# Combine weights by broadcast DMAs from a DRAM scratch instead of selection matmuls, with silu written back to its PSUM bank

## The chip, the cores and the metric

The kernel runs on one core of a Trainium2 chip. The metric is the device time of one execution in microseconds. TensorE is called PE, VectorE DVE, ScalarE ACT, GpSimd POOL, and SyncE SP; SP issues nearly all DMAs.

## The reference

One block of a gated cross-attention model, on 4 batches of 256 tokens with 128 features. The first half is cross-attention over 1601 context rows; the second half, which this change touches, is a mixture of experts with 16 experts of 64 hidden units, and one shared expert of 128:

```python
weights, idx = _gate(x, w_gate)          # sigmoid scores, best 2 of 4 groups, top 4 experts, normalized
combine = (jax.nn.one_hot(idx, E) * weights[..., None]).sum(1)          # [tokens, 16]
g = jax.nn.silu(jnp.einsum('th,efh->tef', x, w1_e))
u = jnp.einsum('th,efh->tef', x, w3_e)
routed = jnp.einsum('tef,ehf,te->th', g * u, w2_e, combine)
shared = _swiglu(x, w1_s, w3_s, w2_s)    # (silu(x @ w1.T) * (x @ w3.T)) @ w2.T
x = x + jnp.tanh(g_ffn[0]) * (routed + shared)
```

## The kernel before, in words

Each of the five engines runs its own list of instructions in the order in which the code writes it, and they meet only through semaphores. Nothing reorders them.

The attention runs over 4 batches, two query tiles of 128 tokens each. Its tail (`attend(3)`, L998, `residual(3)`, L688, for the last batch) overlaps the first FFN steps.

The FFN works on two halves of 512 tokens (`HALVES`), with features or hidden units on the partitions and tokens along the row. A half has nine steps (`FT`): step 0 of a half is the shared expert, steps 1 to 8 take two experts each (2 x 64 hidden units fill 128 partitions). Over both halves the steps are numbered 0 to 17, so 0 and 9 are shared and 16 are routed. One step is:

- `up(i)`, PE: two products into PSUM banks, `h1[i % 2]` and then `h3[i % 2]`. Each is three fp32r matmuls of 128x512 (L915, L916, L917: high and low parts of weights and tokens).
- `silu_of(i)`, ACT (L522): silu of `h1` into SBUF.
- `spread_weights(i)`, PE (L1074, routed steps only): one matmul of a 0/1 selection matrix `sel` with the transposed combine weights `combT`, which puts each expert's weight for each token on that expert's 64 partitions, in a PSUM bank `spread[i % 2]`.
- `gate(i)`, DVE (L814, shared L811): silu times `h3`. `combine(i)`, DVE (L824): that times `spread`, which gives `z`.
- `z_high(i)`, ACT (L528), and POOL (L422): split `z` into a high and a low fp32r part.
- `down(i)`, PE (L1094, L1095, L1097): three matmuls into the half's output bank. PE does it three steps late (`LAG`), so its list in the loop is up(i), spread(i), down(i-3), up(i+1) and so on. The last two steps use one fp32 product instead (L1089).

Two waits in `up(i)` matter: the product into `h1[i % 2]` waits until silu(i-2) has read the bank, and the product into `h3[i % 2]` waits until gate(i-2) has. The DVE also computes the routing of each half in four parts (`router(h, 0..3)`, L732 to L781), which leaves `comb`; PE transposes it (`turn_comb(h)`, L1038, four 128x128 blocks per half), and ACT moves it to SBUF (`move_comb(h)`, L532). The router of the first half runs at the end of the attention, that of the second inside steps 3 to 5. `finish(h)` (L834) adds the result to the residual, and SP stores it (L354).

Of the kernel before, what the change touches and what calls it, by code (L numbers as in the profile page):

```python
# [29 lines left out]
P = 128  # L30
# [50 lines left out]
def build(nc, x, ctxT, ctxN, ctxTail, wq, wk, wvT, wgT, w1T, w3T, w2T, g_xattn, g_ffn, outT):  # L81
    with ExitStack() as stack:
# [54 lines left out]
        comb = sb("comb", [P, HTILES, P])  # L137
        combT = sb("combT", [P, TOKENS], F32R)
        sel = sb("sel", [P, EXPERTS * HIDDEN], F32R)
# [21 lines left out]
        gated = [early[:, k * BANK:(k + 1) * BANK] for k in (2, 3)]  # L161
        z = [early[:, k * BANK:(k + 1) * BANK] for k in (4, 5)] + [cT[:, 0, 0:BANK]]
        out_sb = xnT
        sel_raw = xn[:, :, :].rearrange("p a b -> p (a b)")
# [9 lines left out]
        spread = [ps_t[:, 0, :], ps_t[:, 1, :]]  # L174
# [13 lines left out]
        s_sel = sem("s_sel")  # L188
# [48 lines left out]
        s_spread = sem("s_spread")  # L237
# [7 lines left out]
        l_out = sem("l_out")  # L245

# [61 lines left out]

        def pieces(i):
# [8 lines left out]
        def _(sp):  # L318
# [31 lines left out]
            sp.dma_start(w_raw[:, 0, :], w2T).then_inc(l_w[2], 16)  # L350
            for n in range(PIECES * HALVES):
# [7 lines left out]
        def _(pool):  # L359
# [36 lines left out]
            for c in range(NCH):  # L396
                cT_low(2, c)

            sel3 = sel_raw.rearrange("p (e f) -> p e f", f=HIDDEN)
            pool.wait_ge(s_xT, NGROUP)  # L400
            nc.gpsimd.memset(sel_raw, 0.0).then_inc(s_fill, 1)
            pool.wait_ge(s_fill, 3)
            nc.gpsimd.affine_select(out=sel3, in_=sel3, compare_op=ALU.not_equal, fill=1.0, base=0,
                                    pattern=[[-1, EXPERTS], [0, HIDDEN]], channel_multiplier=1).then_inc(s_fill, 1)
            pool.wait_ge(s_fill, 4)
            nc.gpsimd.affine_select(out=sel3, in_=sel3, compare_op=ALU.not_equal, fill=1.0, base=-EXPERTS,
                                    pattern=[[-1, EXPERTS], [0, HIDDEN]], channel_multiplier=1).then_inc(s_fill, 1)
# [21 lines left out]
        def _(act):  # L429
# [85 lines left out]
            def silu_of(i):  # L515
# [58 lines left out]
            move_pair(first + 3)  # L574
            silu_of(1)
# [6 lines left out]
            move_comb(0)  # L582
            for i in range(2, STEPS):
# [11 lines left out]
                if i == FT:  # L595
                    move_comb(1)
# [3 lines left out]
        def _(dve):  # L600
# [124 lines left out]
            def router(h, part):  # L725
# [45 lines left out]
                if part == 3:  # L771
# [29 lines left out]
            def gate(i):  # L801
# [5 lines left out]
                dve.wait_ge(s_h3, i + 1)  # L807
                for n, m in enumerate(pieces(i)):
# [29 lines left out]
            for b in range(BATCHES):  # L838
                for qt in range(QT):
# [381 lines left out]
```

## Time and profile before

| | us |
|---|---|
| median of 3 runs | 121.32 (121.27 to 121.38) |
| the profiled execution | 121.14 |
| its span, first to last instruction | 119.4 |
| PE busy in the span | 111.5 (93%) |
| DVE busy | 86.1 (72%) |
| ACT busy | 67.3 (56%) |
| POOL busy | 50.5 (42%) |
| mean granted PE clock | 0.997 of full speed |

The profile covers one execution, whose own time is 1.7 us more than its span (start and end around the instructions). Times within the trace are counted from the start of the span. A row of a timeline gives start, duration, engine, source line, operation, output and inputs, and in brackets the idle time of the engine just before it with what ended it. A matmul's row shows about 0.39 us although the next starts 0.23 us later, because matmuls are pipelined: the distance between starts is what one costs.

### The profile page before, as it was taken

The numbers are of one execution on the slowest core, as the hardware profiler recorded it, in microseconds if no ns is written. First come the engines' busy times: TensorE is split into PE (matmuls) and PEld (weight loads), VectorE is DVE, ScalarE is ACT, GpSimd is POOL, SyncE is SP. The second block draws the span as 40 slices with busy tenths as digits, with TensorE's granted clock in tenths as the row PEclk, the third lists the DMA queues.
The fourth block names the chain that finished last, engine by engine and source line by source line (L and its number), as shares of the span: only waits on it lengthen the run. The fifth ranks groups of instructions, "written<-read, shape, count | busy, mean of one in ns | idle before, by whom it ended". The sixth has DMA issues, their size and how long they took to land.

```text
span 119.4 us, 1923 instructions
## 1 busy us (share of the span) xinstructions
PE 111.5 (93%) x578; PEld 93.0 (78%) x578; DVE 86.1 (72%) x255; ACT 67.3 (56%) x148; POOL 50.5 (42%) x51
## 2 busy tenths in 40 slices
PE   5959989999999999999989999999899999999990
PEld 5839977969989999899869798788568878888850
DVE  3478978827759958596999973899999626964452
ACT  4263999578189652937582543898145566435300
POOL 2240731299945708130045240246246927565400
PEclk9999999999999999999999999999999999999998
DMA  2999699960024000000000000000000000110002
GB/s 71 333 359 290 259 416 419 408 253 38 0 29 171 5 0 0 0 0 0 5 0 0 0 3 0 0 0 5 0 0 0 3 0 3 38 50 0 5 3 88
DMA packets 4067, 9.71 MB, mean 81 GB/s; under 512 B 852, under 2 KB 2520, under 8 KB 4056
## 3 DMA queue, kind: packets, MB, share of 16 engines
q1 hardware_dynamic: 3768, 9.45, 21.6%
q10 hardware_dynamic: 288, 0.13, 0.4%
q8 instruction: 5, 0.08, 0.3%
q14 instruction: 6, 0.05, 0.1%
HBM read 9.06 MB, written 0.52 MB: 80 GB/s over the span
## 4 chain that ended last, share of the span: by engine, by line
PE 62%; DVE 16%; DMA 13%; issue 3%; ACT 2%; POOL 2%; DVEq 0%; ACTq 0%; SPq 0%
PE ps_x L985 14%; DMA cT<-in_ctxT 10%; PE ps_s L915 8%; PE ps_s L917 8%; PE ps_s L916 8%; PE ps_x L969 7%; PE ps_x L1074 2%; DMA x_sb<-in_x 2%; PE ps_x L1094 2%; PE ps_x L1095 2%; PE ps_x L1097 2%; DVE probs L814 2%; POOL rstd L369 2%; PE ps_x L998 2%; PE ps_x L1089 1%
## 5 line engine op out<-in xcount | busy, mean ns | idle before, releaser
L985 PE MATMUL ps_x<-pT,cN 128*128 128x256 f32 (+1 forms) x104 | 26.9, 381 | 0.1
L422 POOL TENSOR_TENSOR z_lo<-probs,z_hi 128x512 fp32r<-128x512 f32 x11 | 14.3, 1299 | 13.3 <-ACT z_hi L528 13.3
L985 PEld LDWEIGHTS ps_x<-pT,cN 128*128 128x128 f32 (+1 forms) x104 | 17.7, 190 | 1.8 <-issue 0.5
L814 DVE TENSOR_TENSOR probs<-probs,ps_s 128x512 f32<-128x512 f32 (+1 forms) x17 | 11.0, 655 | 8.4 <-PE ps_s L917 5.2
L657 DVE TENSOR_REDUCE chunk_max<-ps_s 128x1 f32<-128x800 f32 (+2 forms) x21 | 14.2, 708 | 3.7 <-PE ps_s L917 3.7
L969 PE MATMUL ps_x<-ident,probs 128*128 128x128 f32 (+1 forms) x104 | 16.1, 274 | 0.5 <-ACT probs L458 0.5
L522 ACT ACTIVATE probs<-ps_s 128x512 f32<-128x512 f32 (+1 forms) x19 | 10.8, 575 | 9.3 <-PE ps_s L917 9.1
L915 PE MATMUL ps_s<-yT_hi,w_hi 128*128 128x512 f32 x36 | 14.8, 411 | 1.1 <-DVE probs L814 0.7
L369 POOL TENSOR_TENSOR rstd<-vareps,neghalf 128x2 f32<-128x2 f32 (+1 forms) x7 | 6.3, 895 | 21.3 <-DVE vareps L625 21.2
L470 ACT COPY pT<-ps_x 128x512 f32<-128x512 f32 x16 | 9.4, 585 | 9.9 <-PE ps_x L969 9.6
L969 PEld LDWEIGHTS ps_x<-ident,probs 128*128 128x128 f32 (+1 forms) x104 | 12.7, 142 | 2.8 <-ACT probs L458 0.8
L458 ACT ACTIVATE probs<-ps_s,neg_max 128x800 f32<-128x800 f32 (+2 forms) x21 | 14.6, 710 | 0.1
L379 POOL TENSOR_TENSOR cT_lo<-cT,cT_hi 128x800 fp32r<-128x800 f32 (+2 forms) x9 | 10.6, 1199 | 9.1 <-ACT cT_hi L438 9.1
L917 PE MATMUL ps_s<-yT_hi,w_lo 128*128 128x512 f32 x36 | 14.3, 396 | 0.0
L916 PE MATMUL ps_s<-yT_lo,w_hi 128*128 128x512 f32 x36 | 14.2, 394 | 0.0
L387 POOL TENSOR_TENSOR w_lo<-w_raw,w_hi 128x384 fp32r<-128x384 f32 x9 | 8.8, 1001 | 12.6 <-DVE w_hi L652 12.6
L915 PE MATMUL ps_s<-cT_hi,q_hi 128*128 128x400 f32 (+1 forms) x28 | 11.3, 404 | 0.1
L916 PE MATMUL ps_s<-cT_lo,q_hi 128*128 128x400 f32 (+1 forms) x28 | 9.7, 345 | 0.0
L917 PE MATMUL ps_s<-cT_hi,q_lo 128*128 128x400 f32 (+1 forms) x28 | 9.7, 345 | 0.0
L915 PEld LDWEIGHTS ps_s<-yT_hi,w_hi 128*128 128x128 f32 x36 | 6.8, 188 | 3.6 <-DVE probs L814 1.6
L528 ACT CAST z_hi<-probs 128x512 fp32r<-128x512 f32 x11 | 6.8, 617 | 4.5 <-DVE probs L824 4.5
L674 DVE COPY pT<-ps_x 128x512 f32<-128x512 f32 (+1 forms) x12 | 7.1, 599 | 2.7 <-PE ps_x L969 2.6
(127 smaller groups left out, 214.6 us busy)
## 6 DMA issues: line engine op xcount, KB each, us to landing
cN<-in_ctxN SPq DMA_DIRECT2D x4, 768.0 KB
cT<-in_ctxT SPq DMA_DIRECT2D x3, 800.5 KB, 10.6
w_raw<-in_w1T SPq DMA_DIRECT2D x1, 576.0 KB, 10.8
w_raw<-in_w3T SPq DMA_DIRECT2D x1, 576.0 KB, 11.7
w_raw<-in_w2T SPq DMA_DIRECT2D x1, 576.0 KB, 3.8
out_T<-xnT SPq DMA_DIRECT2D x4, 128.0 KB, 1.8
cT<-in_ctxT SPq DMA_DIRECT2D x1, 400.0 KB, 3.7
x_sb<-in_x SPq DMA_DIRECT2D x2, 128.0 KB, 3.3
```

Of the source, the lines that this page charges most:

```text
L379: nc.gpsimd.tensor_tensor(cT_lo[:, b % 2, a:e], cT[:, b % 2, a:e], cT_hi[:, b % 2, a:e].bitcast(F32), ALU.subtract).then_inc(s_cTlo, 1)
L422: nc.gpsimd.tensor_tensor(z_lo[:, k, :], z[i % Z_RING], z_hi[:, k, :].bitcast(F32), ALU.subtract).then_inc(s_zlo, 1)
L458: nc.scalar.activation(probs[:, b % 2, qt, a:e].rearrange("p (k w) -> p k w", k=banks), chunk_scores(s, c), ACT.Exp, bias=neg_max[:, s:s + 1],
L470: nc.scalar.copy(pT[0:r, g % PT_RING, 0:w], ps_t[0:r, g % 2, 0:w]).then_inc(s_pT["act"], 1)
L522: nc.scalar.activation(silu[i % 2][:, m], h1[i % 2][:, m], ACT.Silu).then_inc(s_silu, 1)
L657: nc.vector.tensor_reduce(chunk_max[:, s, c:c + 1], chunk_scores(s, c), AX.XY, ALU.max).then_inc(s_cmax, 1)
L814: nc.vector.tensor_tensor(gated[i % 2][:, m], silu[i % 2][:, m], h3[i % 2][:, m], ALU.mult).then_inc(s_gated, 1)
L915: nc.tensor.matmul(out, lh, rh, start=True, stop=False)
L916: nc.tensor.matmul(out, lh, rl, start=False, stop=False)
L917: return nc.tensor.matmul(out, ll, rh, start=False, stop=True)
L969: ins = nc.tensor.transpose(ps_t[0:rows(t), g % 2, o:o + P], probs[:, b % 2, qt, t * P:t * P + rows(t)], ident[:, :])
L985: ins = nc.tensor.matmul(ps_o[:, 0:SEQ], cN[0:r, b, t * D:(t + 1) * D], pT[0:r, g % PT_RING, n * SEQ:(n + 1) * SEQ], start=(t == 0), stop= ...
```

## The change

The selection matrix, its building on POOL and its cast on DVE go, and so do all 16 selection matmuls. The combine weights of a half are now 64 rows (expert, tile) by 128 tokens: one PE transpose instead of four, one small ACT copy, one DMA of 32 KB to a DRAM scratch `comb_rows`. From there SP issues 16 DMAs a half, two per routed step, each of which reads one expert's 512 weights and writes them to 64 partitions (128 KB written) of SBUF rooms that the attention no longer needs (`cT_hi`, `cT_lo`, `cN`). `move_comb(0)` on ACT and `turn_comb(0)` on PE come earlier, and so do parts 2 and 3 of the first router on DVE.

In a routed step the silu is written back into its own PSUM bank `h1` (all but the last step), `gate(i)` is now silu times weights, and `combine(i)` is that times `h3`. So the bank `h1[i % 2]` comes free only with gate(i), and `h3[i % 2]` only with combine(i).

```diff
+            for h in range(HALVES):
+                sp.wait_ge(s_combT_sb, h + 1)
+                sp.dma_start(comb_rows[h], combT[:, h, :]).then_inc(l_rows[h], 16)
+                if h == 0:
+                    sp.wait_ge(s_score, NCH * TILES)
+                else:
+                    sp.wait_ge(s_pv, PAIRS * BATCHES)
+                sp.wait_ge(l_rows[h], 16)
+                rows_of = comb_rows[h].rearrange("(e t) p -> e (t p)", t=HTILES)
+                for i in range(FT * h + 1, FT * (h + 1)):
+                    for k in range(2):
+                        e = 2 * (i % FT - 1) + k
+                        sp.dma_start(spread_bank(i).bitcast(F32)[k * HIDDEN:(k + 1) * HIDDEN, :],
+                                     rows_of[e:e + 1, :].broadcast_to([HIDDEN, HTOK])
+                                     ).then_inc(l_weights[routed_steps(i) - 1], 16)
...
-            nc.gpsimd.memset(sel_raw, 0.0).then_inc(s_fill, 1)
...
-                if i >= 2:
-                    act.wait_ge(s_z, i - 1)
+                if i == STEPS - 1:
+                    act.wait_ge(s_z, FT + 1)
                 for m in pieces(i):
-                    nc.scalar.activation(silu[i % 2][:, m], h1[i % 2][:, m], ACT.Silu).then_inc(s_silu, 1)
+                    out = h1[i % 2] if in_place(i) else silu[i % 2]
+                    nc.scalar.activation(out[:, m], h1[i % 2][:, m], ACT.Silu).then_inc(s_silu, 1)
...
-                nc.scalar.copy(combT[:, h * HTOK:(h + 1) * HTOK], ps_t[:, 0, :]).then_inc(s_combT_sb, 1)
+                nc.scalar.copy(combT[:, h, :], combT_at[h]).then_inc(s_combT_sb, 1)
...
-                if i == FT:
+                if i == FT - 1:
                     move_comb(1)
...
-                dve.wait_ge(s_h3, i + 1)
+                if is_shared(i):
+                    dve.wait_ge(s_h3, i + 1)
+                else:
+                    dve.wait_ge(l_weights[routed_steps(i) - 1], 32)
...
-                        nc.vector.tensor_tensor(gated[i % 2][:, m], silu[i % 2][:, m], h3[i % 2][:, m],
+                        src = h1[i % 2] if in_place(i) else silu[i % 2]
+                        nc.vector.tensor_tensor(half_z[i % 2][:, m], src[:, m], spread_bank(i).bitcast(F32)[:, m],
                                                 ALU.mult).then_inc(s_gated, 1)
...
-                    dve.wait_ge(s_spread, routed_steps(i))
-                    nc.vector.tensor_tensor(z[i % Z_RING][:, m], gated[i % 2][:, m], spread[i % 2][:, m],
+                    dve.wait_ge(s_h3, i + 1)
+                    nc.vector.tensor_tensor(z[i % Z_RING][:, m], half_z[i % 2][:, m], h3[i % 2][:, m],
                                             ALU.mult).then_inc(s_z, 1)
...
             def up(i):
-                if i >= 2:
+                if i >= 2 and is_shared(i - 2):
                     pe.wait_ge(s_silu, i - 1)
+                elif i >= 2:
+                    pe.wait_ge(s_gated, routed_steps(i - 2))
...
+                if i == 1:
+                    pe.wait_ge(s_combT_sb, 1)
+                if i >= 2:
                     pe.wait_ge(s_z, i - 1)
-                elif i >= 2:
-                    pe.wait_ge(s_gated, routed_steps(i - 2))
...
-                if i == FT + 1:
-                    turn_comb(1)
-                elif i < STEPS - 1:
-                    spread_weights(i)
                 if i == TURN_Y3:
                     turn_y(3)
                 down(i - LAG)
-                if i == FT + 1:
-                    spread_weights(i)
+                if i == FT - 1:
+                    turn_comb(1)
```

How the lists of the engines move. First PE around the transpose of the second half's weights, before: the end of up(10), `turn_comb(1)`, down(7), the selection matmul of step 10, and the start of up(11).

```order
L917 MATMUL ps_s<-yT_hi,w_lo 128x512
L1038 MATMUL ps_x<-ident,comb 128x128 x4
L1094 MATMUL ps_x<-z_hi,w_hi 128x512
L1095 MATMUL ps_x<-z_hi,w_lo 128x512
L1097 MATMUL ps_x<-z_lo,w_hi 128x512
L1074 MATMUL ps_x<-combT,sel 128x512
L915 MATMUL ps_s<-yT_hi,w_hi 128x512
L916 MATMUL ps_s<-yT_lo,w_hi 128x512
```

The same transpose in the changed kernel stands between down(5) and up(9):

```order
L1090 MATMUL ps_x<-z_hi,w_hi 128x512
L1091 MATMUL ps_x<-z_hi,w_lo 128x512
L1093 MATMUL ps_x<-z_lo,w_hi 128x512
L1048 MATMUL ps_x<-ident,comb 64x128
L930 MATMUL ps_s<-yT_hi,w_hi 128x512
L931 MATMUL ps_s<-yT_lo,w_hi 128x512
```

So it moved two steps ahead and is one block instead of four, and no selection matmul stands in the steps any more.

Second, DVE between the last low part of the attention's tokens and `gate(0)`, before (a wide cast of `w_hi`, the sums of the attention, router part 2, a copy, `gate(0)`):

```order
L707 TENSOR_TENSOR yT_lo<-ps_x,yT_hi 128x256
L652 CAST w_hi<-w_raw 128x1152
L680 TENSOR_REDUCE row_sum<-chunk_sum 128x2
L681 RECIPROCAL inv_sum<-row_sum 128x2
L680 TENSOR_REDUCE row_sum<-chunk_sum 128x2
L681 RECIPROCAL inv_sum<-row_sum 128x2
L763 MAX r_top<-r_masked 128x8 x4
L765 TENSOR_REDUCE r_wsum<-r_top 128x4
L766 COPY r_top<-r_masked 128x4x4
L767 TENSOR_SCALAR r_wsum<-r_wsum 128x4
L769 MATCH_REPLACE r_rest<-r_top,r_masked 128x20 x4
L674 COPY pT<-ps_x 128x512
```

and in the changed kernel:

```order
L785 MATCH_REPLACE r_rest<-r_top,r_masked 128x20 x4
L789 RECIPROCAL r_winv<-r_wsum 128x4
L790 TENSOR_TENSOR r_w<-r_masked,r_rest 128x64
L794 TENSOR_TENSOR comb<-r_w,r_winv 128x4x16
L698 TENSOR_REDUCE row_sum<-chunk_sum 128x2
L699 RECIPROCAL inv_sum<-row_sum 128x2
L698 TENSOR_REDUCE row_sum<-chunk_sum 128x2
L699 RECIPROCAL inv_sum<-row_sum 128x2
L692 COPY pT<-ps_x 128x512
L670 CAST w_hi<-w_raw 128x1152
```

Parts 2 and 3 of the router now come first, with `comb` after three operations instead of five, and the wide cast stands behind the copy.

Third, SP, from the last load of weights on:

```order
L361 DMA w_raw<-in_w2T 128x1152
L364 DMA comb_rows<-combT 64x128
L374 DMA cT_hi<-comb_rows 64x512 x12
L374 DMA cT_lo<-comb_rows 64x512 x4
L364 DMA comb_rows<-combT 64x128
L374 DMA cN<-comb_rows 64x512 x16
L380 DMA out_T<-xnT 128x256 x4
```

Before, the four stores of `out_T` followed the load of `w_raw` directly; 34 DMAs have come between.

## Rows read from the trace of the kernel before

**Rows 1.** The page: busy time of each engine (share of the span), instructions.

```profile
PE 111.5 (93%) x578; PEld 93.0 (78%) x578; DVE 86.1 (72%) x255; ACT 67.3 (56%) x148; POOL 50.5 (42%) x51
```

**Rows 2.** Busy time by stretch: us, then busy us (x instructions) of each engine, clock.

```profile
74.00:93.70 19.70, 18.96 (x84) 14.26 (x83) 18.50 (x60) 12.36 (x23) 9.13 (x8) 1.00 0.00 1
93.70:114.30 20.60, 20.60 (x91) 16.43 (x90) 11.76 (x20) 9.68 (x19) 11.06 (x9) 1.00 0.04 14
```

**Rows 3.** Timeline of PE at step 7, which waits for DVE.

```profile
87.15 0.39 PE L915 MATMUL ps_s<-yT_hi,w_hi 128*128 128x512 f32 x1
...
88.16 0.50 PE L915 MATMUL ps_s<-yT_hi,w_hi 128*128 128x512 f32 x1 [0.15 <-DVE probs L814]
...
88.98 0.47 PE L1074 MATMUL ps_x<-combT,sel 128*128 128x512 f32 x1
89.29 0.39 PE L1094 MATMUL ps_x<-z_hi,w_hi 128*128 128x512 f32 x1
```

**Rows 4.** Timeline of PE in steps 10 to 13.

```profile
95.74 0.60 PE L1038 MATMUL ps_x<-ident,comb 128*128 128x128 f32 x4
96.10 0.47 PE L1094 MATMUL ps_x<-z_hi,w_hi 128*128 128x512 f32 x1
...
97.02 0.50 PE L1074 MATMUL ps_x<-combT,sel 128*128 128x512 f32 x1
...
101.08 0.40 PE L1074 MATMUL ps_x<-combT,sel 128*128 128x512 f32 x1
101.31 0.40 PE L1094 MATMUL ps_x<-z_hi,w_hi 128*128 128x512 f32 x1
...
102.01 0.39 PE L915 MATMUL ps_s<-yT_hi,w_hi 128*128 128x512 f32 x1
...
104.33 0.39 PE L915 MATMUL ps_s<-yT_hi,w_hi 128*128 128x512 f32 x1
```

**Rows 5.** Timeline of DVE: steps 5 and 6, two router parts.

```profile
79.27 0.88 DVE L735 TENSOR_TENSOR r_pair<-r_sig 128x32 f32<-128x32 f32 x1
80.07 0.18 DVE L736 TENSOR_TENSOR r_pair<-r_sig 128x32 f32<-128x32 f32 x1
...
87.42 0.69 DVE L814 TENSOR_TENSOR probs<-probs,ps_s 128x512 f32<-128x512 f32 x1
88.14 0.69 DVE L824 TENSOR_TENSOR cT<-probs,ps_x 128x512 f32<-128x512 f32 x1
...
89.21 0.22 DVE L780 TENSOR_TENSOR r_w<-r_w,r_winv 128x64 f32<-128x64 f32 x1
89.46 0.23 DVE L781 TENSOR_TENSOR comb<-r_w,comb 128x64 f32<-128x64 f32 x1
89.64 0.69 DVE L814 TENSOR_TENSOR probs<-probs,ps_s 128x512 f32<-128x512 f32 x1
```

**Rows 6.** Timelines at attend(3): PE, ACT, DVE.

```profile
72.74 0.60 PE L1038 MATMUL ps_x<-ident,comb 128*128 128x128 f32 x4
73.36 0.71 PE L998 MATMUL ps_x<-wv_sb,oT 128*128 128x128 f32 x4
...
72.94 0.37 ACT L476 COPY oT<-ps_x 128x256 f32<-128x256 f32 x1 [2.01 <-PE ps_x L985]
...
71.45 0.67 DVE L814 TENSOR_TENSOR probs<-probs,ps_s 128x512 f32<-128x512 f32 x1
74.11 0.61 DVE L688 SCALAR_TENSOR_TENSOR x<-ps_x,inv_sum,x_sb 128x128 f32<-128x128 f32 x2 [1.99 <-PE ps_x L998]
```

**Rows 7.** DMA issues: KB each, us from issue to landing.

```profile
w_raw<-in_w2T SPq DMA_DIRECT2D x1, 576.0 KB, 3.8
out_T<-xnT SPq DMA_DIRECT2D x4, 128.0 KB, 1.8
wk_sb<-in_wk ACTq DMA_DIRECT2D x1, 64.0 KB, 3.9
wg<-in_wgT SPq DMA_DIRECT2D x1, 8.0 KB, 10.0
```

**Rows 8.** Busy time around the load of w2T; DMA share and GB/s stand last.

```profile
34.20:38.20 4.00, 4.00 (x25) 3.83 (x26) 3.07 (x8) 4.00 (x11) 1.22 (x1) 1.00 0.49 150
```

**Rows 9.** Timeline of SP: two issues, one behind the other.

```profile
2.18 0.91 SPq L325 DMA_DIRECT2D cT<-in_ctxT  x2
3.12 0.43 SPq L328 DMA_DIRECT2D cT<-in_ctxT  x1
```

**Rows 10.** ACT's moves and POOL's split in the FFN.

```profile
93.77 0.62 ACT L528 CAST z_hi<-cT 128x512 fp32r<-128x512 f32 x1
96.38 0.59 ACT L532 CAST combT<-ps_x 128x512 fp32r<-128x512 f32 x1 [1.99 <-PE ps_x L1038]
...
102.90 0.60 ACT L522 ACTIVATE probs<-ps_s 128x512 f32<-128x512 f32 x1 [1.22 <-PE ps_s L917]
...
104.08 1.30 POOL L422 TENSOR_TENSOR z_lo<-probs,z_hi 128x512 fp32r<-128x512 f32 x1 [1.03 <-ACT z_hi L528]
```

More of the change, by code:

```diff
@@ L136, in build @@
         expneg = sb("expneg", [P, HTILES, EXPERTS])
-        comb = sb("comb", [P, HTILES, P])
-        combT = sb("combT", [P, TOKENS], F32R)
-        sel = sb("sel", [P, EXPERTS * HIDDEN], F32R)
+        comb = sb("comb", [P, EXPERTS, HTILES])
+        combT = sb("combT", [EXPERTS * HTILES, HALVES, P])
         z_hi = sb("z_hi", [P, SPLIT_RING, BANK], F32R)
@@ L160, in build @@
         silu = [early[:, k * BANK:(k + 1) * BANK] for k in (0, 1)]
-        gated = [early[:, k * BANK:(k + 1) * BANK] for k in (2, 3)]
+        half_z = [early[:, k * BANK:(k + 1) * BANK] for k in (2, 3)]
         z = [early[:, k * BANK:(k + 1) * BANK] for k in (4, 5)] + [cT[:, 0, 0:BANK]]
         out_sb = xnT
-        sel_raw = xn[:, :, :].rearrange("p a b -> p (a b)")
+        comb_rows = nc.dram_tensor("comb_rows", (HALVES, EXPERTS * HTILES, P), F32).ap()
+        free = [t[:, :, :].rearrange("p a b -> p (a b)") for t in (cT_hi, cT_lo, cN)]
+        free_banks = [(f, k) for f in free[0:2] for k in range(6)][0:FT - 1] + [(free[2], k) for k in range(FT - 1)]
         ps_s = stack.enter_context(nc.psum_tensor("ps_s", [P, 4, BANK], F32))
@@ L173, in build @@
         h3 = [ps_s[:, 2, :], ps_s[:, 3, :]]
-        spread = [ps_t[:, 0, :], ps_t[:, 1, :]]
+        combT_at = [ps_s[0:EXPERTS * HTILES, 3, 0:P], ps_t[0:EXPERTS * HTILES, 0, 0:P]]
         acc = [ps_o, ps_m]
@@ L245, in build @@
         l_out = sem("l_out")
+        l_rows = [sem(f"l_rows{k}") for k in range(HALVES)]
+        l_weights = [sem(f"l_weights{k}") for k in range(STEPS - HALVES)]
         group_tiles = (range(0, QT), range(QT, 2 * QT), range(2 * QT, TILES))
@@ L307, in routed_steps, with spread_bank, in_place @@
             return i + 1 - (i // FT + 1)
+        def spread_bank(i):
+            f, k = free_banks[routed_steps(i) - 1]
+            return f[:, k * BANK:(k + 1) * BANK]
+        def in_place(i):
+            return not is_shared(i) and i < STEPS - 1
         def pieces(i):
@@ L871, in _ @@
                         norm_x(2)
-                    if qt == 1 and b >= 1:
+                    if qt == 1 and 1 <= b < BATCHES - 1:
                         w_high(b - 1)
-                    if b == 3 and qt == 0:
-                        dve.wait_ge(s_fill, 5)
-                        nc.vector.tensor_copy(sel[:, :], sel_raw).then_inc(s_sel, 1)
             first = PAIRS * (BATCHES - 1)
+            router(0, 2)
+            router(0, 3)
             attention_sum(2)
             attention_sum(3)
-            router(0, 2)
             move_pair(first + 2)
+            w_high(2)
             gate(0)
             residual(2)
-            router(0, 3)
             norm_y(2)
@@ L1032, in turn_comb @@
                 pe.wait_ge(s_comb, h + 1)
-                if h == 0:
-                    pair_moved(pe, PAIRS * BATCHES - 2)
-                else:
-                    pe.wait_ge(s_z, FT)
-                for t in range(HTILES):
-                    ins = nc.tensor.transpose(ps_t[:, 0, t * P:(t + 1) * P], comb[:, t, :], ident[:, :])
-                ins.then_inc(s_combT, 1)
+                nc.tensor.transpose(combT_at[h], comb[:].rearrange("p e t -> p (e t)"), ident[:, :]).then_inc(s_combT, 1)
             def up(i):
@@ L1048, in up @@
                     pe.wait_ge(s_yTlo, QT)
-                if i >= 2:
+                if i >= 2 and is_shared(i - 2):
                     pe.wait_ge(s_silu, i - 1)
+                elif i >= 2:
+                    pe.wait_ge(s_gated, routed_steps(i - 2))
                 product(h1[i % 2], (w_hi[:, 0, w_tile(i)], w_lo[:, 0, w_tile(i)],
                                     yT_hi[:, tok], yT_lo[:, tok])).then_inc(s_h1, 1)
-                if i >= 2 and is_shared(i - 2):
+                if i == 3:
+                    logits(3)
+                if i == 1:
+                    pe.wait_ge(s_combT_sb, 1)
+                if i >= 2:
                     pe.wait_ge(s_z, i - 1)
-                elif i >= 2:
-                    pe.wait_ge(s_gated, routed_steps(i - 2))
-                if i == STEPS - 1:
-                    spread_weights(i)
                 product(h3[i % 2], (w_hi[:, 1, w_tile(i)], w_lo[:, 1, w_tile(i)],
                                     yT_hi[:, tok], yT_lo[:, tok])).then_inc(s_h3, 1)
-            def spread_weights(i):
-                if is_shared(i):
-                    return
-                h = i // FT
-                pe.wait_ge(s_combT_sb, h + 1)
-                if i == 1:
-                    pe.wait_ge(s_sel, 1)
-                if i == 1:
-                    pair_moved(pe, PAIRS * BATCHES - i)
-                elif i > 2:
-                    pe.wait_ge(s_z, i - 1)
-                nc.tensor.matmul(spread[i % 2], sel[:, w_tile(i)], combT[:, h * HTOK:(h + 1) * HTOK],
-                                 start=True, stop=True).then_inc(s_spread, 1)
             def down(i):
@@ L1154, in _ @@
             unit(first + 3)
+            turn_comb(0)
             up(1)
@@ L1163, in _ @@
             weigh(first + 6)
-            turn_comb(0)
             attend(3)
```

24 lines of the change are left out of this document (3 added, 21 removed).

## The prediction

> **What bounds the kernel now.** I read the busy times first, then stretches, then single waits. Over the span PE is busy for 93% [rows 1], and the granted clock of both stretches below is 1.00, the level of 2.4 GHz [rows 2], so what ends the kernel is PE or what makes PE wait. The FFN splits in two stretches [rows 2]. From 93.7 to 114.3 us PE is busy for 20.60 of 20.60 us and DVE for 11.76: PE alone sets the pace. From 74.0 to 93.7 us PE is busy for 18.96 of 19.70 and DVE for 18.50: DVE carries the second half's router there, and the reader is to see in the timeline of step 7 [rows 3] that PE has run ahead (the product into h1 at 87.15) and then waits for DVE before the product into h3 at 88.16. That instant is where the two stretches meet: gate(5) on DVE ends at 87.42 + 0.69 = 88.11 [rows 5], and from 88.16 on PE never waits again for more than a tenth. So a saving of PE work counts only behind that instant; ahead of it PE would only wait longer for DVE.
>
> **What the change takes from PE.** A step in the second stretch takes 104.33 - 102.01 = 2.32 us [rows 4] for ten matmuls, and the selection matmul in it 101.31 - 101.08 = 0.23. Sixteen of them go, 3.7 us in all. Ahead of the meeting point stand those of steps 1 to 6; behind it those of step 7, step 8 and steps 10 to 17, ten of them: -2.3 us. Two of these were dearer than 0.23: the one at 88.98 took 0.31, and the one at 97.02 stood 0.15 idle for ACT's copy of combT and took 0.1 more to start [rows 3, 4]: -0.3 more. turn_comb(1), four blocks, took 96.10 - 95.74 = 0.36 [rows 4]; one block of the same kind is a quarter, 0.1: -0.3. Sum: -2.9.
>
> **What it gives back.** The bank h1 now comes free with gate(i-2), not with silu(i-2), and h3 with combine(i-2), not gate(i-2). In the second stretch that costs nothing: PE needs 9 x 0.23 = 2.1 us a step, DVE two operations of 0.7 (1.4 us), ACT two of 0.6 (1.2), POOL one of 1.3 [rows 5, 10]; all fit below 2.1. At the meeting point it costs once. The product into h1 of step 7, which before was done ahead of the wait, now stands behind gate(5): PE has three matmuls more to do after 88.1, +0.7. The silu in PSUM I take at its old 0.6, and gate and combine at their old 0.69: each still reads one operand from PSUM and one from SBUF. ACT has 0.9 us a step to spare, so even a silu half as long again moves nothing.
>
> **The first half's part.** turn_comb(0) stood in front of attend(3), from 72.74 on, while ACT copied oT from 72.94 to 73.31, which attend(3) needs; attend(3) began at 73.36 [rows 6]. Without it PE waits for that copy instead, so nothing is gained, and since one block (0.1) now stands earlier, everything from here is 0.1 late: +0.1. This is the piece of the chain that starts DVE's full stretch (residual(3) at 74.11). On DVE the fewer router operations of half 1 (two of 0.22, near 89.3 [rows 5]) come after gate(5), and DVE then has the time anyway. The sel cast on DVE and three POOL operations go from a part of the attention where PE was fed without them: 0. Starting again after a wait costs PE about 0.1, and there will be one or two more such waits: +0.1. Sum: -2.9 + 0.7 + 0.1 + 0.1 = -2.0.
>
> **The DMA chain, which must be hidden.** It is new: ACT copy, 32 KB to DRAM, a wait on SP, two broadcasts for the first step. No row shows a broadcast of this size. Lower bound: a 128 KB store landed 1.8 us after issue [rows 7]. A large load, 576 KB, landed after 3.8 us, and in that time the DMA engines were busy for 0.49 x 4.0 = 2.0 us [rows 8]; so some 1.8 us is fixed, and 128 KB adds 2.0 x 128/576 = 0.45: 2.3. Upper bound: 3.9 for 64 KB when other loads were under way, 10.0 for 8 KB in the thick of the loads [rows 7]; the latter I exclude, since the DMA engines are idle in the FFN (share 0.00 and 0.04 [rows 2]). I take 1.8 for the store and 2.3 for a broadcast. SP issues one every 0.47 us (3.12 less 2.18, halved [rows 9]), so the pair for a step is there 1.8 + 0.5 + 2.3 = 4.6 us after the ACT copy, and later pairs follow every 0.95 us, against 2.1 us in which PE uses one.
>
> Second half, counted in the changed kernel: gate(5) ends at 88.2 (0.1 late). DVE then does combine(5), the last router part (0.5), and two operations each for steps 6 and 7: 88.2 + 0.7 + 0.5 + 2.8 = 92.2. ACT does z_high(7), 0.6, and then the copy of combT, at most 0.6 [rows 10] and for a quarter of the columns nearer 0.3: 93.2. The pair for step 10 is there at 97.8, gate(10) ends at 98.5. Who waits: behind gate(10) on DVE is all later work, and on PE up(12), which begins at 88.2 + 5 x 2.1 + 0.1 = 98.8. So there are 0.3 us to spare, and the cost is 0. If that cover is gone, each us of delay is a us of PE time, since PE never catches up. First half: the copy follows turn_comb(0) at about 66.1, the pair is there at 70.7. gate(1) stood at 71.45 and residual(3), queued behind it, at 74.11 [rows 6]; gate(1) may end up to 74.1, so 2.7 us to spare. The 34 issues on SP end about 103, before the store of half 0 asks for them to end (it waits for finish(0), near there); the last stores are behind nothing.
>
> Here a page speaks against the change. The Trainium skill, "DMA: Bandwidth & Descriptors", section "Anatomy of one DMA — SWDGE (gpsimd) path", gives about 2.0 us fixed per DMA plus bytes/436e3, and warns that the completion can take surprisingly long when the target is HBM. That is for another queue than SP's. By it, as an estimate, the chain is 2.1 + 0.5 + 2.3 = 4.9 us, which would just use up the cover; the trace's own store to HBM, at 1.8 with 128 KB, does not show the surprise.
>
> **The sum.** The profiled execution took 121.14 (span 119.4), 0.2 below the median. It gets 119.1; against the median of 121.32, 119.3.
>
> **Rivals.**
> 1. *The weights of the second half come late, but not ruinously.* With 3.9 us for the broadcast instead of 2.3 the pair lands at 99.4, 1.3 beyond the end of the cover: -2.0 + 1.3 = -0.7, 120.6. For it: the cover is only 0.3. Against it: idle DMA engines.
> 2. *Slower.* The same place, with 3.9 for the store too: the pair lands at 101.5, 3.4 beyond: +1.4, 122.7. It decides from a chain of over 4.6 + 0.3 + 2.0 = 6.9 us between copy and pair. A pair that takes over 2.1 us, because 64 reads of one DRAM row may not spread, would do it too, in each of seven steps; a pair is 256 KB, 1.7 us even at the 150 GB/s that the row shows as a mean with idle time in it [rows 8].
> 3. *More gain, because DVE's stretch gets shorter.* Small DVE operations on SBUF are at times stretched while POOL works: L735 took 0.88 where the next one takes 0.18, at 79.27 with POOL's z_lo under way [rows 5]. The change shifts who meets whom. One such stretch less is 0.7 less (118.6), one more 0.7 more (120.0).
> 4. *No gain: the selection matmuls were hidden, and DVE is the bound throughout.* Against it are 20.6 busy us of PE in 20.6 [rows 2]. It would give 121.3.
>
> The Trainium skill, "DMA: Bandwidth & Descriptors", section "Rules for kernel authors", says that two transfers to disjoint partition halves serialize on the same 16 engines. The pairs here are such halves. By it the second of a pair moves its data behind the first; as the issues are 0.47 apart, the estimate changes by nothing, and a pair would need some 0.6 us of its 2.1.
>
> **How the numbers follow.** My case (-2.0, from 118.8 to 119.9 by small waits and lesser stretches) 0.55; rival 3 with more gain 0.15; rival 1, 119.9 to 121.0, 0.17; rival 4 0.04; rival 2 0.09. Predicted time 119.3. The range leaves out rival 2 and the best of rival 3: 118.4 to 120.9. A measurement can tell 0.2% (0.24 us) from no change. Faster holds my case, rival 3 and nearly all of rival 1: 0.86; same 0.05; slower 0.09.
>
> **What the profile after would show.** A step in the second stretch of 2.1 us with PE still busy throughout, and no wait of PE for weights. More idle PE between 74 and 93 than the 0.7 us of before, all for DVE. The h1 product of step 7 (or of whichever step PE waits at) after the wait, not before. attend(3) still at about 73.4 with PE idle ahead of it. The first broadcast pair landing about 4.6 us after each copy. gate(10) is the place to look: if DVE waits there for a DMA beyond 98.1 us, the forecast is off by that much, and if each later gate waits for DMAs too, rival 2's second form holds. If PE keeps waiting for DVE beyond step 8, the release of the banks by gate and combine costs more than the 0.7 counted.

## The result: 119.45 us, 1.6% less than before, and the profile after

The changed kernel took 119.45 us (median of 4 runs, 119.19 to 121.48), beside 121.35 for the kernel before on the same chip (121.27 to 121.39). The ratio is 0.984, 95% interval 0.9805 to 0.9875. The ratio leaves out the run of 121.48, whose mean granted clock was 0.986 where the others had 0.995 to 1.00, and the ratios below leave out the slowest runs of that kind in the same way, four of 12 in the kernel with the later transpose. The forecast was 119.3. An interval of some 0.4 us to either side can't separate small steps, so below I also use a second measure from each profile: the FFN stretch, from the start of the FFN's first PE product to the end of DVE's last operation. It is 56.37 us before and 54.69 in the changed kernel. Each kernel has one profile, so this measure has no interval of its own; two kernels that should be alike, and proved so below, gave 54.69 and 54.67 by it.

The page of the changed kernel, busy times (answers to [rows 1]). PE has 22 fewer matmuls and is busy for 4.4 us less, in a span 1.9 us shorter.

```profile
span 117.5 us, 1872 instructions
PE 107.1 (91%) x556; PEld 89.5 (76%) x556; DVE 82.4 (70%) x249; ACT 66.5 (57%) x148; POOL 46.6 (40%) x48
```

Busy time by stretch of the changed kernel, columns as in [rows 2].

```profile
74.00:93.70 19.70, 16.93 (x75) 12.35 (x75) 18.11 (x58) 12.58 (x25) 9.77 (x8) 1.00 0.18 56
93.70:112.00 18.30, 17.95 (x78) 14.16 (x77) 11.88 (x20) 9.07 (x18) 10.37 (x8) 1.00 0.44 132
```

In the first stretch PE is idle for 2.8 us where it was idle for 0.7 [rows 2]: the matmuls that went from there became waiting time. In the second PE is still the bound, but for 0.35 us of idle time.

PE's timeline in the changed kernel: the FFN's first product, attend(3), the three waits for DVE in the first stretch, the transpose of the combine weights, and two starts of a step in the second stretch (start, us, then the instruction; in brackets the idle time before it and what ended it).

```profile
60.56 0.47 PE L930 MATMUL ps_s<-yT_hi,w_hi 128*128 128x512 f32 x1 [0.33 <-DVE yT_lo L725]
...
73.03 0.71 PE L1013 MATMUL ps_x<-wv_sb,oT 128*128 128x128 f32 x4 [0.46 <-ACT oT L493]
...
81.19 0.50 PE L930 MATMUL ps_s<-yT_hi,w_hi 128*128 128x512 f32 x1 [0.87 <-DVE probs L831]
...
85.00 0.50 PE L930 MATMUL ps_s<-yT_hi,w_hi 128*128 128x512 f32 x1 [1.43 <-DVE probs L831]
...
87.84 0.50 PE L930 MATMUL ps_s<-yT_hi,w_hi 128*128 128x512 f32 x1 [0.47 <-DVE probs L831]
...
92.16 0.27 PE L1048 MATMUL ps_x<-ident,comb 128*64 128x128 f32 x1
92.19 0.48 PE L930 MATMUL ps_s<-yT_hi,w_hi 128*128 128x512 f32 x1
...
94.37 0.39 PE L930 MATMUL ps_s<-yT_hi,w_hi 128*128 128x512 f32 x1
...
96.44 0.40 PE L930 MATMUL ps_s<-yT_hi,w_hi 128*128 128x512 f32 x1
```

The product at 87.84 is that into h1 of step 7, behind gate(5): the meeting point of the two stretches. The step is now 96.44 - 94.37 = 2.07 us, where it was 2.32 [rows 4]. The one wait in the second stretch stands at step 12; first its row with the one before it, then what made it late, on DVE, ACT and SP.

```profile
98.30 0.40 PE L1093 MATMUL ps_x<-z_lo,w_hi 128*128 128x512 f32 x1
99.05 0.51 PE L930 MATMUL ps_s<-yT_hi,w_hi 128*128 128x512 f32 x1 [0.35 <-DVE probs L831]
```

```profile
98.31 0.69 DVE L831 TENSOR_TENSOR probs<-ps_s,cN 128x512 f32<-128x512 f32 x1 [3.58 <-DMA cN<-comb_rows]
```

```profile
92.47 0.26 ACT L550 COPY combT<-ps_x 64x128 f32<-64x128 f32 x1 [0.15 <-PE ps_x L1048]
...
95.27 0.58 ACT L540 ACTIVATE ps_s<-ps_s 128x512 f32<-128x512 f32 x1 [1.00 <-PE ps_s L932]
```

```profile
92.75 0.46 SPq L364 DMA_DIRECT2D comb_rows<-combT  x1
94.57 10.03 SPq L374 DMA_DIRECT2D cN<-comb_rows  x16
```

DVE waits 3.58 us for the broadcast pair of step 10. The ACT copy ended at 92.73, the store was issued at 92.75, the first broadcast at 94.57, and gate(10) began at 98.31: 5.6 us from copy to use, where 4.6 was forecast. Up(12) could have begun 0.23 after the matmul before it, at 98.53, and began at 99.05: 0.5 us lost. Its first matmul then took 0.35 to the next start instead of 0.23, so that the wait cost 0.6 with its restart. No other gate of this kernel waits for a DMA; 16 issues in 10.03 us are 0.63 each, 1.25 a pair, against the 2.07 of a step in which one pair is used. The page's list of DMA issues gives the medians (KB each, us from issue to landing):

```profile
cN<-comb_rows SPq DMA_DIRECT2D x16, 128.0 KB, 3.0
```

### The profile page after: what moved, and what is told of

Same layout as the page of the kernel before. It is cut to its first block, busy times and chain, and to the rows that moved or that the text cites. A ratio compares the mean times of both kernels' runs of the same rounds, so it can differ in the third digit from the quotient of the medians.

```text
span 117.5 us, 1872 instructions
## 1 busy us (share of the span) xinstructions
PE 107.1 (91%) x556; PEld 89.5 (76%) x556; DVE 82.4 (70%) x249; ACT 66.5 (57%) x148; POOL 46.6 (40%) x48
## 4 chain that ended last, share of the span: by engine, by line
PE 56%; DVE 17%; DMA 15%; issue 3%; ACT 3%; POOL 2%; DVEq 0%; SPq 0%; ACTq 0%
PE ps_x L1000 15%; DMA cT<-in_ctxT 9%; PE ps_s L930 8%; PE ps_x L984 7%; PE ps_s L932 7%; PE ps_s L931 7%; DVE probs L831 3%; DMA cN<-comb_rows 3%; POOL rstd L395 2%; DMA x_sb<-in_x 2%; PE ps_x L1091 2%; PE ps_x L1090 2%; PE ps_x L1093 2%; PE ps_x L1013 2%; DMA comb_rows<-combT 1%
## 5 line engine op out<-in xcount | busy, mean ns | idle before, releaser
L540 ACT ACTIVATE ps_s<-ps_s 128x512 f32<-128x512 f32 x15 | 8.7, 582 | 7.3 <-PE ps_s L932 7.3
L455 ACT CAST cT_hi<-cT 128x800 fp32r<-128x800 f32 (+2 forms) x12 | 7.0, 640 | 3.3 <-DMA cT<-in_ctxT 3.3
```

The lines of the kernel that those rows point to most:

```text
L540: nc.scalar.activation(out[:, m], h1[i % 2][:, m], ACT.Silu).then_inc(s_silu, 1)
```

## The experiments

**Where a matmul counts.** Theory: what PE is spared ahead of step 7 is worth nothing, what it is spared behind it is worth itself. Rival: matmuls count alike wherever they stand. Both kernels put one extra matmul of the size of the old selection behind the h3 product, into a bank that nothing reads: the first in steps 7, 8 and 10 to 17, where ten selection matmuls had been, the second in steps 3 to 6.

```diff
+                if i in (7, 8) or 10 <= i < STEPS:      # second kernel: if 3 <= i <= 6:
+                    nc.tensor.matmul(ps_t[:, 1, :], w_hi[:, 1, w_tile(i)], yT_hi[:, tok], start=True, stop=True)
```

> The changed kernel with ten matmuls of 128x512 put back on PE at the places of the old selection matmuls of steps 7, 8 and 10 to 17; they write a PSUM bank that nothing reads, so the result is the same. Theory (PE alone sets the pace behind step 7): 10 x 0.23 = 2.3 us more, less the 0.45 us that PE now stands waiting at step 12 and would fill: +1.9, 121.3. Rival (something else paces, the matmuls were hidden): within 0.3 of the changed kernel, 119.5.

> The changed kernel with four such matmuls put back at steps 3 to 6, where nothing reads them either. Theory (DVE paces the stretch up to step 7, PE only waits less): 0 to +0.1, 119.5. Rival (a matmul costs wherever it stands): 4 x 0.23 = +0.9, 120.4.

Measured: ten late ones 121.40 us, ratio to before 1.0021 (0.9994 to 1.0048); four early ones 119.29, ratio 0.9832 (0.9791 to 0.9873). The FFN stretch goes from 54.69 to 56.50, +1.8, with the late ones and stays (54.67) with the early ones. First stretch of the kernel with the early four, then the second stretch of the one with the late ten:

```profile
74.00:93.70 19.70, 17.76 (x79) 13.09 (x79) 18.32 (x58) 12.35 (x24) 9.59 (x8) 1.00 0.18 58
```

```profile
93.70:112.00 18.30, 18.30 (x80) 14.63 (x79) 10.71 (x18) 9.08 (x17) 10.15 (x9) 1.00 0.41 132
```

The early four raise PE's busy time by 0.83 us and end nothing later; the late ten undo the gain whole. Both times are as expected (121.3 and 119.5): the theory holds, the rival falls. The late ones cost 1.8 and not 2.3 because they filled the wait at step 12: the same 0.5 us, seen from the other side.

**How late the weights may come.** Three kernels move the transpose and its copy: one step earlier, one step later, and one later with ten unread matmuls at the start of up(12), so that PE works where it would have waited. Theory: each us beyond the cover is a us. Rival: the wait is made up later.

```diff
-                if i == FT - 1:      # at move_comb(1) and at turn_comb(1)
+                if i == FT - 2:      # the later kernels: i == FT
...
+                if i == 12:          # the filled kernel only, first in up(i)
+                    for _ in range(10):
+                        nc.tensor.matmul(ps_t[:, 1, :], w_hi[:, 1, w_tile(i)], yT_hi[:, tok], start=True, stop=True)
```

> The changed kernel with the transpose and the copy of the second half's weights one step earlier on PE and ACT (behind step 7's work, not step 8's). The weights should land 1.5 us earlier. Theory (PE stands 0.35 us plus a restart of 0.1 at step 12 because gate(10) waits for them): -0.4, 119.0, and DVE waits for no DMA beyond the time at which PE needs it. Rival (that stall has another cause, such as the bank release itself): 0.

> The changed kernel with the same transpose and copy one step later. Theory (the cover is used up and each us of lateness is a us of PE time): the copy comes 2.1 us later, so +2.1, 121.5. Rival (later steps win some of it back, since DVE, ACT and POOL have slack and PE has three steps in hand): +0.5 to +1.2, 120.0 to 120.7.

> turn_late, with ten matmuls that nothing reads in front of the product that waited 2.3 us at step 12; they run in the time in which PE stood idle. Theory (in turn_late the idle stretch was followed by 3.5 us at half the clock, eight matmuls at 0.43 instead of 0.23, 1.5 us, and the idle is what brought it): the wait stays, the half clock goes: about 1.5 below the turn_late median, 121.2, and the granted clock stays at 1.00. Rival (the drop has another cause, such as the DMA load at that time): the clock drops all the same, and the time is that of turn_late or more, 122.7 or above.

Measured: early 119.0, as expected, ratio 0.980 (0.9766 to 0.9834), FFN stretch 54.03, 0.66 less than the changed kernel. By the ratios alone the two can't be told apart (the changed kernel's interval is 0.9805 to 0.9875); by the profiles the 0.66 is the wait at step 12 with its restart, 0.5 and 0.1. Late 122.69 (121.28 to 123.43), ratio 1.0072 (1.0036 to 1.0107), stretch 58.14, +3.45. Late and filled 121.67, 0.5 above what was expected, ratio 1.0023 (0.9991 to 1.0055), stretch 56.58, +1.89. In the early kernel the last thing that gate(10) waits for is no longer the DMA but ACT's z_high, and PE doesn't wait for gate(10) at all:

```profile
97.07 0.69 DVE L831 TENSOR_TENSOR probs<-ps_s,cN 128x512 f32<-128x512 f32 x1 [1.81 <-ACT z_hi L546]
```

In the late kernel there are two effects. First DVE's wait, then PE's rows at step 12:

```profile
100.74 0.69 DVE L831 TENSOR_TENSOR probs<-ps_s,cN 128x512 f32<-128x512 f32 x1 [5.63 <-DMA cN<-comb_rows]
```

```profile
101.48 0.80 PE L930 MATMUL ps_s<-yT_hi,w_hi 128*128 128x512 f32 x1 [2.29 <-DVE probs L831]
102.08 0.63 PE L931 MATMUL ps_s<-yT_lo,w_hi 128*128 128x512 f32 x1
102.50 0.63 PE L932 MATMUL ps_s<-yT_hi,w_lo 128*128 128x512 f32 x1
```

The same kernel by stretches around it; the third figure from the end is the granted clock.

```profile
98.00:99.00 1.00, 1.00 (x6) 0.65 (x4) 0.00 (x0) 0.44 (x1) 0.22 (x1) 1.00 0.26 98
99.00:101.00 2.00, 0.20 (x1) 0.00 (x0) 0.26 (x1) 0.00 (x0) 0.00 (x0) 1.00 0.62 191
101.00:102.00 1.00, 0.52 (x1) 0.50 (x2) 0.97 (x2) 0.00 (x0) 0.00 (x0) 0.74 0.59 209
102.00:104.00 2.00, 2.00 (x6) 1.53 (x5) 1.65 (x4) 1.44 (x3) 1.12 (x1) 0.50 0.62 216
104.00:105.00 1.00, 1.00 (x4) 0.77 (x4) 0.97 (x2) 0.38 (x1) 0.71 (x2) 0.55 0.43 156
105.00:106.00 1.00, 1.00 (x6) 0.83 (x5) 1.00 (x3) 0.00 (x0) 0.75 (x1) 1.00 0.64 227
```

PE stood idle for 2.29 us, and when it began again the granted clock fell to 0.50, the level of 1.2 GHz, for some 3.4 us: eight matmuls stand at 0.35 to 0.60 us, most at 0.43, instead of 0.23, some 1.5 us more. That agrees with 3.45 - 1.89 = 1.56, the difference to the filled kernel, where in the profile PE had no idle time there and the clock stayed at 1.00:

```profile
93.70:112.00 18.30, 18.30 (x80) 14.39 (x80) 10.27 (x17) 8.77 (x17) 9.54 (x9) 1.00 0.41 132
```

In 9 of the late kernel's 12 runs the mean granted clock was 0.986 (122.27 to 123.43 us), in 3 it was 1.00 (121.28 to 121.54): so a step of lateness costs about 2 us by itself, and 1.5 more where the clock falls. In the filled kernel gate(10) came as late (5.62 us of waiting), yet only one of 12 runs had 0.986, so the idle time of PE, and not the DMAs, brought most of these falls. A low mean doesn't need such a wait: the two kernels ran on different chips, and of the kernel before 3 of 17 runs had 0.986 too beside the filled one, and one of 23, with 0.972, beside the late one. As to the lateness itself, gate(10) began 39.68 us after the FFN's first product in the late kernel and 37.75 in the changed one, 1.93 later, and PE's cost was 1.89: one for one as the theory says. The rival falls.

**The order of gate and combine, and silu in PSUM.** Two kernels on top of the early one (so that the weights are no issue). One gives up only the silu in PSUM: silu goes to SBUF, and the wait of the h1 product is again on silu(i-2). The other gives up the weights-first order too: gate = silu times h3, combine = that times the weights, and the waits for the banks as before the change.

```diff
             def in_place(i):
-            return not is_shared(i) and i < STEPS - 1
+            return False
...
-                        nc.vector.tensor_tensor(half_z[i % 2][:, m], src[:, m], spread_bank(i).bitcast(F32)[:, m],
+                        nc.vector.tensor_tensor(half_z[i % 2][:, m], src[:, m], h3[i % 2][:, m],   # old order only
...
-                    nc.vector.tensor_tensor(z[i % Z_RING][:, m], half_z[i % 2][:, m], h3[i % 2][:, m],
+                    nc.vector.tensor_tensor(z[i % Z_RING][:, m], half_z[i % 2][:, m], spread_bank(i).bitcast(F32)[:, m],
```

> turn_early, but with the multiplications in the old order and silu in SBUF again: gate is silu times h3, combine is that times the weights in SBUF. So h1 comes free with silu and h3 with gate, as before the change, while the selection matmuls stay gone. Theory (the later release of the banks costs one h1 product, 0.7 us, where PE waits for DVE at step 7): 0.7 below turn_early, 118.3. Rival (combine now reads two SBUF operands, and such an operation is stretched while POOL works, up to 0.7 us in each step where they meet): slower than turn_early by 1 us or more, 120 or above.

> turn_early, but silu goes to SBUF; the weights still come first. Now gate reads two SBUF operands, h1 comes free with silu, h3 with combine as in the changed kernel. Theory of the bank release: the h1 product of step 7 is done ahead of the wait again, but h3 waits 0.7 longer than in the old order, so 0.0 to 0.7 below turn_early, 118.3 to 119.0. Rival of two SBUF operands: as for early_old_order, slower by 1 us or more.

Measured: old order 119.8, ratio 0.9858 (0.9811 to 0.9906), FFN stretch 54.66; silu in SBUF 119.53, ratio 0.9833 (0.9783 to 0.9883), stretch 54.52. Against the early kernel (54.03) they are 0.63 and 0.49 longer. Neither expectation was met: the theory had them shorter, the rival longer by 1 us or more. The rival is right in kind, though the intervals of the ratios overlap the early kernel's (0.9766 to 0.9834), so that the difference rests on the profiles. DVE's rows, first of the old order, then of silu in SBUF:

```profile
81.14 1.57 DVE L840 TENSOR_TENSOR probs<-probs,cT_hi 128x512 f32<-128x512 f32 x1
...
90.47 1.44 DVE L840 TENSOR_TENSOR probs<-probs,cT_hi 128x512 f32<-128x512 f32 x1
```

```profile
87.18 1.15 DVE L833 TENSOR_TENSOR probs<-probs,cT_hi 128x512 f32<-128x512 f32 x1
...
90.79 1.07 DVE L833 TENSOR_TENSOR probs<-probs,cT_lo 128x512 f32<-128x512 f32 x1
```

POOL beside the old order, then beside silu in SBUF:

```profile
80.88 1.29 POOL L439 TENSOR_TENSOR z_lo<-cT,z_hi 128x512 fp32r<-128x512 f32 x1 [1.12 <-ACT z_hi L548]
```

```profile
86.48 1.30 POOL L439 TENSOR_TENSOR z_lo<-probs,z_hi 128x512 fp32r<-128x512 f32 x1 [2.47 <-ACT z_hi L548]
```

In these two kernels a multiplication with both operands in SBUF that began while POOL was splitting a tile took longer than 0.69 us, up to 1.75, and ended about 0.55 after the split did: 81.14 + 1.57 = 82.71 against 80.88 + 1.29 = 82.17. One that began before the split kept its 0.69, and then the split took longer, 1.37 to 1.82 instead of 1.30. With one operand in PSUM, both keep their time (the changed kernel's 0.69 at 81.17, inside the split from 80.90 to 82.19). The Trainium skill, "GPSIMD Engine Reference", section "1. Specifications", names the SBUF interfaces that POOL shares with VectorE, with two SBUF inputs as a case of contention; the trace agrees. With silu in SBUF the 0.46 that gate(5) took longer (87.18) is the whole 0.49. In the old order DVE's 0.88 more at 81.14 is nearly paid back by the 0.7 of the h1 product; what is left comes mostly from the split on POOL at 92.65, for which the third matmul of down(6) waits, 94.44 where it could have begun at 94.21:

```profile
92.65 1.74 POOL L439 TENSOR_TENSOR z_lo<-probs,z_hi 128x512 fp32r<-128x512 f32 x1 [1.28 <-ACT z_hi L548]
```

```profile
93.98 0.40 PE L1090 MATMUL ps_x<-z_hi,w_lo 128*128 128x512 f32 x1
94.44 0.50 PE L1092 MATMUL ps_x<-z_lo,w_hi 128*128 128x512 f32 x1
```

So the silu in PSUM is what lets the weights come from SBUF without costing DVE or POOL time. The old order's profile also has a PE wait of 2.31 us, after which the clock stayed at 1.00, though 3 of its 6 runs had mean clocks of 0.981 to 0.986; so its median may hold some of that loss too.

```profile
85.83 0.50 PE L929 MATMUL ps_s<-yT_hi,w_hi 128*128 128x512 f32 x1 [2.31 <-DVE probs L830]
```

**Is DVE's stretch really the router?** One kernel leaves out parts 0 to 2 of the second half's router and half of part 3; the second half uses the first half's weights. Theory: the meeting point comes earlier until PE binds. Rival: the banks' later release holds PE anyway.

```diff
             def router(h, part):
+                if h == 1 and part < 3:
+                    return
```

> The changed kernel without the router work of the second half on DVE (its parts 0 to 2 and half of part 3 are left out; the second half gets the combine weights of the first, so the output is another). Theory (DVE alone holds PE back in the stretch up to step 7): the idle of PE in that stretch, 0.9 + 1.4 + 0.5 us and the restarts, goes: 2.5 to 3.0 less, 116.5 to 116.9. Rival (PE is held by the new bank release whatever DVE's load): 1 us less or under, 118.4 or above.

Measured: 117.08, 0.2 above the expected range, ratio 0.9614 (0.9566 to 0.9662), FFN stretch 52.04, -2.65. First stretch:

```profile
74.00:93.70 19.70, 18.86 (x86) 14.74 (x85) 13.73 (x27) 14.11 (x27) 11.07 (x9) 1.00 0.19 61
```

PE is busy for 18.86 us, as before the change, with DVE at 13.73. One wait of 0.84 us is left, the rest of PE's waiting was the router:

```profile
81.32 0.50 PE L933 MATMUL ps_s<-yT_hi,w_hi 128*128 128x512 f32 x1 [0.84 <-DVE probs L834]
```

It is the first of the three waits of the changed kernel (0.87 there), and the router doesn't explain it. PE waits for gate(3), since that now frees the bank, but DVE itself stands idle for silu(3), which on ACT comes behind the load of its function table. The rows of ACT and DVE in this kernel:

```profile
78.57 1.28 ACT L540 ACT_TABLE_LOAD   x1
```

```profile
80.57 0.69 DVE L834 TENSOR_TENSOR probs<-ps_s,cT_hi 128x512 f32<-128x512 f32 x1 [2.30 <-ACT ps_s L540]
```

So of the 2.8 us that PE waits in the first stretch of the changed kernel, about 0.85 would stay without the router.

**Do 64 reads of one row cost something?** In the changed kernel the 64 partitions of a broadcast read the same 2 KB of DRAM. This kernel lets them read 64 windows of 2 KB whose starts are 480 B apart, so that they overlap (and the weights are other numbers), with the same number of bytes and DMAs.

```diff
-                                     rows_of[e:e + 1, :].broadcast_to([HIDDEN, HTOK])
+                                     bass.AP(tensor=comb_rows.tensor, offset=h * EXPERTS * HTILES * P,
+                                             ap=[[120, HIDDEN], [1, HTOK]])
```

> The changed kernel, but each of the 32 DMAs reads 64 different windows of 2 KB, 480 bytes apart, from the scratch instead of 64 times the same 2 KB; the weights, and so the output, are wrong ones. Sizes, issues and waits are the same. Rival to the plain reading (64 reads of one DRAM row are slow, which makes the landing 3.0 us instead of the 2.3 forecast): landing 2.3 to 2.5 and the wait at step 12 gone, 119.0. Theory (a transfer of 64 rows to 64 partitions costs 3.0 whatever it reads): landing 3.0 as before, 119.4.

Measured: 119.2, ratio 0.9833 (0.9801 to 0.9865), FFN stretch 54.22, -0.47.

```profile
cN<-comb_rows SPq DMA_DIRECT2D x16, 128.0 KB, 2.8
```

```profile
98.45 0.69 DVE L832 TENSOR_TENSOR probs<-ps_s,cN 128x512 f32<-128x512 f32 x1 [3.17 <-POOL z_lo L440]
```

The median landing of 2.8 proves little (kernels that read one row gave 2.8 to 3.1). From the first issue, at 95.14, to gate(10) it is 3.31 us here; in the changed kernel 98.31 - 94.57 = 3.74, in the eight other kernels whose gate(10) (in the old order combine(10)) waited for the pair 3.57 to 3.69, and in the early kernel, where it waited for ACT, 3.53. So reading one row costs 0.2 to 0.4 us a pair, or more, since here gate(10) waited last for POOL. It was enough to bring the loss at step 12 down to 0.1 us and its restart; most of what a broadcast takes over my 2.3 stays with the 64 windows. The truth lies between the theory (landing 3.0) and the rival (2.3 to 2.5). The time of the whole kernel can't tell, and as the windows overlap, the test covers the single row only, not reads that share nothing.

**A version from these readings.** The second half's router parts 1 to 3 move one step later on DVE, so that they spread over steps in which PE is ahead, and the transpose stands in front of down(5), its copy in front of z_high(7).

```diff
-                if i == TURN_Y3 - 1:   # router(1, 1); (1, 2) at TURN_Y3, (1, 3) at + 1
+                if i == TURN_Y3:       # router(1, 1); (1, 2) at + 1, (1, 3) at + 2
...
+                if i == FT - 1:
+                    turn_comb(1)
                 down(i - LAG)
-                if i == FT - 1:
-                    turn_comb(1)
```

> The changed kernel with the second half's router parts 1, 2 and 3 each one step later on DVE, the transpose of the weights directly behind up(8) on PE, and the copy ahead of z_high(7) on ACT. Theory (DVE holds PE back until the router is done, PE alone counts from there, and the weights must be there in time): PE leaves the DVE-bound stretch one step further on, which trades a PE step of 2.1 us for 1.4 us of DVE, and L771 (1.08 us where it takes 0.43 alone) no longer meets POOL: together 1.0 to 1.4 us, less idle PE between 74 and 93, and the 0.45 at step 12 stays or goes: 117.5 to 118.4. Rival (the weights then come later against PE, and gate(10) takes the gain back): 119.2 or above, with a PE wait of over 1 us at step 12.

Measured: 118.33, ratio to before 0.9773 (0.9734 to 0.9812), FFN stretch 53.58, 1.11 less than the changed kernel: as expected, and the shortest time of a complete kernel in the study, though its interval, 0.9734 to 0.9812, overlaps at the edge with the changed kernel's (0.9805 to 0.9875) and well with that of the early transpose (0.9766 to 0.9834). PE waits at steps 5, 7 and 8 and no longer at step 12; the waits at 7 and 8:

```profile
86.97 0.50 PE L931 MATMUL ps_s<-yT_hi,w_hi 128*128 128x512 f32 x1 [0.97 <-DVE probs L831]
...
89.82 0.50 PE L931 MATMUL ps_s<-yT_hi,w_hi 128*128 128x512 f32 x1 [0.46 <-DVE probs L831]
```

```profile
93.70:112.00 18.30, 18.30 (x79) 14.66 (x79) 12.37 (x21) 9.09 (x17) 11.00 (x9) 1.00 0.41 130
```

Some 0.6 us of the gain is the wait at step 12 with its restart; the rest, about 0.5, comes from PE leaving DVE's stretch a step later (step 8 begins 28.93 us after the FFN's first product, 29.50 in the changed kernel). One part of the theory failed: L771 met POOL again (its split at 84.57) and took its 1.08 us as before.

## Why the prediction was right, and the one step that was short

- **The meeting point** (gate(5) ends at 88.2, PE starts behind it): right. It ended at 87.79, 0.27 of which is that the whole FFN began earlier, and counted from the FFN's first product, 27.23 us after it, where before it was 27.28.
- **-2.9 behind it, +0.7 for the h1 product, +0.1 for restarts**: right. From the first product behind the meeting point to DVE's end was 117.20 - 88.16 = 29.04 us before and is 115.25 - 87.84 = 27.41, 1.63 less with the 0.5 us lost at step 12, so 2.1 without it. The terms, without the first half's, make 2.1. (That PE never waited there for more than a tenth was not quite so before: the 0.15 at 97.02, which the prediction itself counts.)
- **Ahead of the meeting point nothing is gained**: right. PE's idle time there rose from 0.7 to 2.8 us, and putting four matmuls back cost 0.0. That all of it would be for DVE was not quite right: 0.87 goes back to silu(3) on ACT.
- **First half, +0.1**: too dear by 0.16. attend(3) began 73.03 - 60.56 = 12.47 us after the FFN's first product, 12.53 before, with PE idle ahead of it for ACT's copy, as forecast.
- **One transpose block 0.1**: right. The next matmul began 0.03 behind it (92.19) and took 0.31 to the one after instead of 0.23, together 0.11.
- **The DMA chain, 4.6 us, hidden with 0.3 to spare**: this step failed in its size. The chain took 5.6: the store took its 1.8 to the next issue, the issue of a broadcast 0.63 instead of 0.47, its landing 3.0 instead of 2.3, and about 0.1 went to the start of gate(10). I had priced the issue by loads of other shapes and the landing by a large load's share. The copy came 0.5 earlier than counted (92.73 for 93.2), but up(12) could have come 0.27 earlier too (98.53 for 98.8), since the whole FFN did. So 1.0 more for the chain, less 0.2 and less the 0.3 to spare, gives the 0.5 us lost where I wrote 0. Rival 1, late but not ruinously, is thus partly what happened, at 0.5 instead of 1.3. "Each us of delay is a us of PE time" held (+1.9 for one step's lateness).
- **The estimate by the Trainium skill** ("DMA: Bandwidth & Descriptors", section "Anatomy of one DMA — SWDGE (gpsimd) path") of 2.3 for a broadcast, from a fit for another queue, was too low as mine was, its 2.1 for the store too high. Its 4.9 for the chain came closer than my 4.6, to a measured 5.6.
- **Rival 3** (DVE's stretches): the two long small operations are there as before, 0.96 at L751 (0.88 before) and 1.08 at L771 (1.08), so it neither gave nor took more than 0.1. **Rival 4** falls with the late ten matmuls. **Rival 2** was one step away: the later transpose gives 122.69.
- **Silu, gate and combine at their old price**: right, 0.58 and 0.69. The prediction named the one operand in PSUM, but I hadn't seen what hangs on it: with both in SBUF, DVE or POOL pays.

In all, the FFN stretch is 56.37 - 54.69 = 1.68 us shorter. The forecast's -2.0 with the 0.5 of the wait, and 0.16 less for the first half, is -1.66. The profiled executions differ by 1.95, since the FFN's first product also began 0.27 earlier (60.56 for 60.83); that start lay between 60.52 and 61.20 in the kernels of this study, none of which changes what stands ahead of it, so I count it as chance. That the predicted time was met to 0.15 us is thus in part luck: one term was off by 0.5, and 0.16 too much for the first half and the 0.27 of an earlier start made most of it up.

## What to carry to other kernels

Find the last instant at which the busiest engine waits for another, and count what it is spared only behind that instant. When a short chain of DMAs replaces work of an engine, price each link from a transfer of the same shape, and if the cover is thinner than the doubt about the sum, start the chain a step earlier: here it was worth 0.66 us by the profiles, and a step later cost 1.9, or 3.5 with what it did to the clock. Keep one operand of a VectorE multiplication in PSUM where GpSimd works beside it.

## What the runs showed of the hardware that I had not expected

- A PE wait of 2.29 us late in the kernel was followed in the profile by some 3.4 us at a granted clock of 0.50, which cost 1.5 us more; 9 of that kernel's 12 runs had the mean clock that goes with it, 0.986, and one of 12 with the wait filled. After a wait of 2.31 us in another kernel's profile the clock stayed at 1.00. What decides between them is open.
- A broadcast of one DRAM row to 64 partitions (128 KB written) landed 3.0 us after issue and took SP 0.63 us to issue. The same number of bytes from 64 overlapping windows came at least 0.2 to 0.4 us sooner, in one profile. Whether the rest comes from the number of partitions or from rows of 2 KB wasn't tried.
- A VectorE multiplication of 128x512 with both operands in SBUF that began during POOL's split of 1.30 us ended about 0.55 after the split, up to 1.75 us in all; one that began before the split kept its 0.69, and the split took up to 1.82. With one operand in PSUM they were 0.69 and 1.30 side by side.
